# A DLRM tower: a Relu ahead of the pair moves, and layer 1 of tile 2 around the halves of the last gram

### What is the reference?

```python
e = jnp.stack([tbl_0[ids[:, 0]], ..., tbl_25[ids[:, 25]]], axis=1)
T = jnp.concatenate([r_dense[:, None, :], e], axis=1)      # (512, 27, 128)
Z = jnp.einsum('bnd,bmd->bnm', T, T)
z = Z[:, iu0, iu1]                                         # n < m: 351 columns
h = jnp.concatenate([z, r_dense], axis=1)                  # (512, 479)
h = jnp.maximum(h @ W_top1 + b_top1, 0.0)                  # 479 x 512
h = jnp.maximum(h @ W_top2 + b_top2, 0.0)                  # 512 x 256
y = h @ W_top3                                             # 256 x 1
```

### Which lines change?

Two lists are reordered. In the ScalarE list, Relu 1 of tile 0 and two copies of tile 2 go ahead of the pair moves of tile 1, and the moves of the first half of tile 3 go ahead of Relu 1 of tile 2. In the TensorE list, the last two column chunks of layer 1 of tile 2 go from ahead of the last set's turn to between the halves of the last gram, the turn of set 2 goes ahead of the first two chunks, and the dense part of layer 1 of tile 3 and all of layer 2 of tile 2 go behind the second half. No instruction is added or taken away by the listing.

```diff
             turn(3, 1)
+            turn(3, 2)
             layer1_pairs(2, 0, 2)
-            turn(3, 2)
-            layer1_pairs(2, 2, 4)
             turn(3, 3)
             layer3(1)
             gram_half(LAST, 0)
+            layer1_pairs(2, 2, 4)
+            gram_half(LAST, 1)
             layer1_dense(LAST)
-            layer2(2, 0, 1)
-            gram_half(LAST, 1)
-            layer2(2, 1, 2)
+            layer2(2, 0, 2)
             layers_last()
...
             take_kept(6, 2 * TILE, BATCH)
-            move_pairs(1)
             relu1(0)
             take_set(2, 2)
             take_set(2, 3)
+            move_pairs(1)
             act.wait_ge(s_b2, 16)
             relu2(0)
...
             take_set(3, 3)
+            move_half(3, 0)
             relu1(2)
-            move_half(3, 0)
             move_half(3, 1)
```

### Where does the old version spend its time?

The page is one execution under the profiler, slowest core; times in us unless marked ns, Lnnn a source line. Parts: engine busy times, 40 slices in busy tenths (PEclk is TensorE's granted clock), DMA queues, the critical chain, the costliest instruction groups (busy, mean ns, idle before and its releaser), DMA issues.

```text
span 113.1 us, 3537 instructions
## 1 busy us (share of the span) xinstructions
PE 101.5 (90%) x1556; PEld 87.2 (77%) x1556; DVE 64.8 (57%) x141; ACT 58.7 (52%) x98; POOL 61.0 (54%) x64
## 2 busy tenths in 40 slices
PE   4999999999999999999999995789999997439992
PEld 4988577888888888889788985777889976429790
DVE  5299979999999999999190218020620025250100
ACT  5033099939849369583229808710495436081031
POOL 2377877777777777787677767777710000000000
PEclk9999999999999999999999999999999999975599
DMA  2889999689499499571112121212210000000000
GB/s 61 244 325 415 363 387 400 210 185 384 143 246 388 128 270 328 152 224 52 52 46 71 54 52 46 74 48 52 57 42 0 0 6 6 0 0 6 0 0 1
DMA packets 7091, 15.61 MB, mean 138 GB/s; under 512 B 2051, under 2 KB 3075, under 8 KB 7076
## 3 DMA queue, kind: packets, MB, share of 16 engines
q1 hardware_dynamic: 5076, 11.32, 29.2%
q0 software_dynamic: 1856, 3.80, 11.3%
q10 hardware_dynamic: 144, 0.26, 0.9%
HBM read 15.38 MB, written 0.00 MB: 136 GB/s over the span
## 4 chain that ended last, share of the span: by engine, by line
PE 36%; POOL 36%; issue 14%; DMA 5%; ACT 5%; DVE 2%; ACTq 0%
POOL rows L275 36%; PE gram L352 9%; PE kept_ps L376 8%; PE kept_ps L389 5%; ACT pairs L500 3%; PE turned L407 3%; DMA ids_all<-ids 3%; PE kept_ps L365 3%; PE kept_ps L407 2%; DMA rows<-table,ids_all 2%; PE turned L293 2%; PE kept_ps L397 1%; PE kept_ps L416 1%; PE gram L416 1%; DVE folded L650 1%
## 5 line engine op out<-in xcount | busy, mean ns | idle before, releaser
L275 POOL DMA_INDIRECT rows<-table,ids_all x58 | 60.3, 1040 | 20.7 <-issue 17.4
L633 DVE TENSOR_SCALAR onehot<-ids_sb,row_ids_sb 125x1024 fp32r<-125x1024 int32 (+2 forms) x56 | 34.2, 657 | 2.2 <-DMA ids_sb<-lookup_ids 2.2
L324 PE MATMUL kept_ps<-onehot,high 125*128 125x512 f32 (+1 forms) x88 | 27.9, 391 | 0.0
L332 PE MATMUL kept_ps<-onehot,low 125*128 125x512 f32 (+1 forms) x88 | 27.4, 385 | 0.2 <-DVE low L641 0.2
L650 DVE COPY folded<-gram 128x224 f32<-128x224 f32 x8 | 3.1, 389 | 31.8 <-PE gram L352 31.8
L534 ACT COPY vectors<-turned 128x512 f32<-128x512 f32 (+1 forms) x16 | 17.5, 1142 | 4.3 <-PE turned L293 4.3
L332 PEld LDWEIGHTS kept_ps<-onehot,low 125*128 125x128 f32 x88 | 16.3, 188 | 4.3 <-DVE low L641 1.7
L524 ACT COPY vectors<-kept_ps 128x512 f32<-128x512 f32 (+3 forms) x16 | 13.4, 972 | 11.9 <-PE kept_ps L332 11.9
L500 ACT COPY pairs<-folded 27x128 f32<-27x128 f32 (+3 forms) x40 | 10.6, 265 | 16.4 <-DVE folded L652 15.9
L324 PEld LDWEIGHTS kept_ps<-onehot,high 125*128 125x128 f32 x88 | 15.7, 188 | 2.3
L518 ACT CAST high<-table_sb 125x2048 fp32r<-125x2048 f32 (+1 forms) x7 | 11.9, 1703 | 9.4 <-DMA table_sb<-stacked 9.4
(11 more groups left out here) (45 smaller groups left out, 58.5 us busy)
## 6 DMA issues: line engine op xcount, KB each, us to landing
table_sb<-stacked SPq DMA_DIRECT2D x12, 512.0 KB, 7.1
ids_sb<-lookup_ids SPq DMA_DIRECT2D x5, 512.0 KB, 4.6
w_sb<-w SPq DMA_DIRECT2D x5, 256.0 KB, 4.2
rows<-table,ids_all POOLq DMA_INDIRECT x58, 4.2
w_sb<-w SPq DMA_DIRECT2D x1, 512.0 KB, 3.5
ids_sb<-lookup_ids ACTq DMA_DIRECT2D x1, 256.0 KB, 4.4
ids_sb<-lookup_ids SPq DMA_DIRECT2D x1, 256.0 KB, 6.2
dense_rows<-dense SPq DMA_DIRECT2D x1, 256.0 KB, 10.2
```

What stands on the lines that cost most here:

```text
L275: pool.indirect_dma_start(rows[:, t % ROW_TILES, g, :], None, tables[tile_tables(t)[g]], bass.IndirectOffsetOnAxis(ids_all[:, first_id + g ...
L324: pe.matmul(bank(i)[:, first:], high[slot][:, at, c, :], onehot[:, n % ONEHOT_RING, j, first:], start=(c == 0), stop=False)
L332: last = pe.matmul(bank(i)[:, first:], low[slot][:, at, c, :], onehot[:, n % ONEHOT_RING, j, first:], start=False, stop=(c == CHUNKS - 1))
L633: dve.tensor_scalar(onehot[:, chunk % ONEHOT_RING, 0:n, first:], ids_sb[slot][0:TABLE_PARTS, at:at + n, first:], row_ids_sb[:, c:c + 1], N ...
```

### What were the times without the change?

| what | before |
|---|---|
| median time of 3 runs | 114.64 us |
| profiled execution: its own time | 114.94 us |
| profiled execution: span | 113.1 us |
| mean granted TensorE clock | 0.970 |
| PE busy / PEld busy | 101.5 us (90%) / 87.2 us (77%) |
| DVE / ACT / POOL busy | 64.8 us / 58.7 us / 61.0 us |
| chain that ended last | PE 36%; POOL 36%; issue 14%; DMA 5%; ACT 5%; DVE 2% |

### What was expected?

Past 66 us the kernel was taken to be bound by TensorE's list and its waits, above all the tail. Gains of 1.6 + 1.6 + 0.8 + 3.0 = 7.0 us gave 107.6 us, range 105.3 to 111.0 us.

### What happened to the run time?

Run time went down by 6.5%.

The kernel takes 107.06 us, the median of 4 runs (106.86 to 107.36), against 114.66 us before (4 runs, 114.05 to 114.93): ratio 0.9346, 95% interval 0.9302 to 0.939. One thing is needed to read the other times: the stretch at TensorE's lower clock is not equally long in every run of the kernel before (on one chip 112.93 to 113.61 us at a mean clock of 0.985, 114.64 and 114.75 us at 0.970, 115.22 us at 0.955), so where the clock falls, traces and runs of equal mean clock are compared.

What follows compares the result with a forecast made beforehand.

Steps and rivals of the forecast that it cites:

- third term: Tail, from the end of the last gram's first half to the last layers: 8.8 us becomes some 8 us, 0.8 us gained.
- the other three: Earlier Relu 1 of tile 0, 1.6 us; sixteen layer 1 matmuls off the way to the last gram, 1.6; clock, 3.0.
- Relu 1 of tile 0 no longer waits for the moves of tile 1: Ahead of layer 2 of tile 0, where TensorE idles 1.72 us: the Relu starts about 1.6 us sooner and later work follows.
- Sixteen matmuls leave the way to the last gram: Ahead of the last gram: 1.79 us of layer 1 leave its way; 1.6 us kept, as ScalarE copies come close to binding.
- The stretch from the first half's end to the last layers: In the tail: 8.8 us falls to some 8 us, as about 3.1 us of matmuls fill the 2.9 us wait; 0.8 us gained.
- with most of the gaps staying: Between the last gram's first half and the last layers: most gaps without a shown releaser remain, leaving some 8 us.
- The clock: At the last layers, run at clock 0.50 after a 1.9 us stop: keeping TensorE busy through the moves gives back about 3 us.
- The rival that was named: TensorE's unexplained gaps grow as waits shrink and the clock falls as before: about 114.5 us; within 1% was given 0.05.

### Why was the prediction right, and where it was not?

The measured time is 107.06 us where 107.6 us was predicted, in a range of 105.3 to 111.0 us. The main cause of the outcome: the last layers of tile 3 start 4.74 us sooner (96.56 instead of 101.30 us), and they run at the full clock, which makes the stretch from their start to the last copy 2.86 us shorter (7.12 instead of 9.98 us). The forecast is 0.5 us too long because its third term is 0.76 us too small; the errors of the other three (0.20 us too much, 0.18 us too little, 0.14 us too much) nearly cancel, which is luck.

Point by point:

- **Relu 1 of tile 0 no longer waits for the moves of tile 1: 1.6 us were predicted.** The Relu and the layer 2 behind it start 1.40 us sooner. With this move alone the last layers started 1.26 us sooner, and without it (the tail reordered alone) the kernel took 108.33 us, 1.27 us more than with both. Right, a little too large.
- **Sixteen matmuls leave the way to the last gram: 1.6 us.** The gram's first half starts 1.78 us sooner beyond the Relu's share. It is a gain only together with the next term, which takes these matmuls in again behind the first half; by itself it is not worth 1.6 us: with those matmuls between the halves and the rest of the tail as before, the last layers start only 0.5 us sooner beyond a lead of 0.25 us that was there already. The second half sets their start, since its fold and moves come last, and in that run the first half's lead was mostly used up before the second half.
- **The stretch from the first half's end to the last layers: 0.8 us predicted, 1.56 us measured.** This is the term that was mis-sized, and the step that failed is "with most of the gaps staying". Of two gaps without a releaser (0.78 and 1.48 us, 2.26 us in all) one of 0.66 us is left; the other shows only as 128 gram matmuls in 1.45 instead of 1.27 us, and 0.24 us of waiting for Relu 1 of tile 2 is new.
- **The clock: 3.0 us predicted, 2.86 us measured.** In the kernel before, TensorE stood still for 1.48 us in the last gram and 1.88 us ahead of the last layers, and the granted clock fell about 1.0 us into the second of these stops, was 0.50 when the last layers began at 101.30 us and stayed there until about 107.3 us. With 14 useless transposes in the second of these and nothing else changed, the first sixteen matmuls of the last layers took 2.05 instead of 3.78 us and the last copy started 2.84 us sooner. The size hangs on the run compared, and that it came out so close is in part luck: the stretch at the lower clock is shorter in runs of the kernel before with a mean clock of 0.985, and these took 0.7 us (one chip) and 1.4 us (another) less than its runs at 0.970, the mean clock of the trace that was forecast from. In the changed kernel (4 runs) and with the tail reordered alone (6 runs) the mean clock was 0.999 or 1.00 in every run.
- **The rival that was named, that the unexplained gaps grow by what the waits shrink,** is real but small: with the Relu moved alone the two gaps grew from 2.26 to 2.85 us and took back 0.59 us of a lead of 1.85 us. In the changed kernel they did not grow, as what stands between them changed.

What the prediction did not see is that the pieces of the tail are worth little apart. The sixteen matmuls between the halves gave 0.5 us of start, the fill behind the second half alone 0.8 us (100.51 us), both together about 3.3 us: 3.61 us with the tail reordered alone, less a lead of 0.27 us. That run also has the moves of the first half ahead of Relu 1 of tile 2 on ScalarE; what this swap gives was not run alone. The reason is the gap. With nothing between the halves, 256 gram matmuls of 10 ns follow each other, and TensorE stood still for 2.70 us inside the second half, behind which the clock fell to 0.50 for a while in the run traced. With sixteen matmuls of 2.05 us in all between them, the second half ran through in 1.45 us. So the sixteen matmuls of layer 1 between the halves shorten the gap in the way of the second half, and the fill behind covers the wait; the gain needs both.

That the gaps belong to places of the instruction list, and not to the gram or to layer 2, was shown by adding work: with 64 useless matmuls put into the earlier wait for Relu 1 of tile 0, the gap in the second half came behind its matmul 59 instead of 122 and took 0.45 instead of 1.48 us. That kernel has more to do and the old order of the tail, and took 110.58 us (108.95 to 111.56) where the kernel before took 114.18 us (113.81 to 114.97). That in these gaps TensorE waits for loads of instructions is inferred, for the profile shows nothing that ends them; but it rests on more than their places. The queue of the profile that carries instructions moves 0.20 MB in 12 packets, and the trace's records give each of them 16384 bytes. In the kernel before, two of them start at 92.36 and 95.72 us, and the gaps in the tail end at 94.63 and 98.09 us, 2.3 and 2.4 us behind. Windows of 0.1 us around the two starts (164 GB/s over 0.1 us is 16.4 KB):

```profile
92.30:92.40 0.10, 0.10 (x28) 0.10 (x15) 0.00 (x0) 0.00 (x0) 0.00 (x0) 1.00 0.55 164
95.70:95.80 0.10, 0.10 (x33) 0.10 (x19) 0.00 (x0) 0.00 (x0) 0.00 (x0) 1.00 0.70 164
```

The same holds for all 21 gaps that end with "issue" in TensorE's matmuls past 66 us of the eight traces: each ends 2.27 to 2.87 us behind the start of such a transfer, whether the gap is 0.18 or 2.70 us long.

The Trainium skill, in "Runtime: NRT & Kernel Launch", section "Instruction fetch mechanics", says that instructions are refilled in blocks of 16 KiB, 256 instructions. The traces agree, with transfers of 16384 bytes and gaps 128 matmuls and their 128 weight loads apart. The same section holds that the fetch is hidden because dispatch is slower than the refill. If the gaps are such loads, the traces here disagree, with gaps of up to 2.70 us behind gram matmuls.

One thing stays open: how much of the clock's fall belongs to the gap and how much to the wait for the moves. With the order of before, all 14 runs on two chips fell. With the wait filled and the gap of 1.48 us left, one run of four still fell (0.985). With the wait left, two of four fell where the gap was 0.45 us, two of four where it was 0.97 us, and three of four where the gaps were 1.10 and 1.75 us. With a gap of 2.70 us and the wait covered, two of four fell. With both shortened, none of ten.

### What carries over to other kernels?

Ahead of a wait that ends in the last stage, work that is needed anyway belongs behind the instruction that starts the waited-for chain, not ahead of it: it shortens the way to that chain, covers the wait and keeps the clock up. Where a list has long runs of very short matmuls, look for idle time that the profile puts down to "issue", count the instructions between two such gaps, and put longer matmuls of another tile between the runs. And try the parts of a reordering together before any is thrown away: here two parts that gave the last layers 0.5 and 0.8 us apart gave them 3.3 us together, with a small swap on ScalarE.

### What did the runs show of the hardware that was not expected?

- Gaps of TensorE without a releaser stand 128 matmuls (and their 128 weight loads) apart in its instruction list. Added instructions ahead of them move them: 64 more matmuls moved one by 63. They are longer where the 128 matmuls before them ran faster: 1.48 us behind 6 matmuls of layer 2 and 122 of the gram, 2.70 us behind 128 of the gram, 0.45 us behind 59 and 53 of the gram's halves with 8 of the dense part and 8 of layer 2 between them.
- Every one of 21 such gaps in eight traces ends 2.27 to 2.87 us behind the start of a transfer of 16384 bytes in the instruction queue.
- A kernel with 64 more matmul instructions than before was 3.6 us faster by its median (110.58 against 114.18 us): its gaps past 70 us come to 0.45 us in its trace, those of the kernel before to 3.07 us, and its clock fell less often.
- The same kernel's clock falls in one run and not in the next: the kernel with these 64 added matmuls took 108.95 and 109.69 us at a mean clock of 1.00, 111.47 and 111.56 us at 0.984 and 0.983.
